# A buffer of gathered rows refilled in four quarters instead of as a whole, in a graph layer on one core

## The chip, the cores and the metric

The kernel runs on one core of one Trainium2 chip. The metric is the device time of one execution in microseconds (us), the median of several runs. All engines of the core (TensorE or PE, VectorE or DVE, ScalarE or ACT, GpSimd or POOL, and SyncE or SP, which here only issues transfers) run their own instruction streams and meet at semaphores.

## The reference

The layer works on N = 8192 nodes with D = 128 features and a dense adjacency matrix of 8192 x 8192 floats (268 MB). Cut to what matters:

```python
h = relu(layernorm(x))
d = 1 / sqrt(sum(A, -1))
z = leaky_relu((d * (A @ (d * h))) @ W1 + b1, 0.1)
S = exp(-sqrt(max(|z_i - z_j|^2, 0) + 1e-10) / 2)      # all pairs of nodes
S = where(rank of S in its row < 4, S, 0)              # the 4 nearest of each node
A2 = S + A
d2 = 1 / sqrt(sum(A2, -1))
out = x + (d2 * (A2 @ (d2 * h))) @ W2 + b2
```

The product with A2 is split: A times w, with w = d2 * (h @ W2), is dense and runs on TensorE; S times w has four entries a row, and is a gather of four rows of w for each node, a multiplication by four weights and a sum.

## The kernel before, in words

**Tiling.** The nodes are cut in 16 slabs of 512 columns (SLAB), each slab in four tiles of 128. The transposed adjacency matrix lies in HBM in blocks of 128 x 2048 floats (1 MB); a slab has 16 such blocks. All blocks go through a ring of four 1 MB slots in SBUF. SP issues the load of a block once PE has freed its slot.

**Passes.** The first pass reads all blocks, sums columns and begins the first product. The second pass reads part of them again for the rest of the product. Then comes the search for the four nearest of every node, and beside it an early part (four blocks a slab) of the last product. The last pass, which the change touches, reads the other 12 blocks of every slab (LAST_QUADS = 12). For each block ACT rounds two halves to a high part (`high_parts`, line 649), DVE subtracts to get the low part (`low_parts`, line 877, two instructions a block), and PE multiplies both (`split_product`, lines 1104, 1105 and 1110). The order on each engine is written out by hand.

**The last pass on DVE.** `last_pass(slab)` (line 1027) goes over the positions 0 to 11. At positions 2 to 5 it also runs `neighbour(slab - 1, 0..3)` (line 992): a multiplication of 128 x 512 gathered values by weights in place (line 999), and a sum over the four neighbours into `near` (line 1002). At positions 8 to 11 it runs the four steps of `output(slab - 1, ...)` (lines 1010, 1013, 1017, 1022). The neighbours of the last slab stand behind the loop.

**The gathers on GpSimd.** `gat` holds the gathered rows of one slab: 4 tiles x 4 neighbours x 128 floats, 1 MB. `gathers(slab)` (line 549) waits until `near_made` says that all four sums of the slab before are taken, copies 16 index columns to `gather_i` (line 553), waits for that copy, and issues 16 indirect transfers of 128 rows each (line 558), all of which raise one semaphore, `gathered`. DVE waits for all 16 before the first `neighbour` of the slab:

```python
if c == 0:
    dve.wait_ge(gathered, slab * (16 * GATHERS) + 16 * GATHERS)
```

On GpSimd the slabs 1 to 15 are a loop of the instruction stream (`pool.Fori`), the first slab stands ahead of it. GpSimd does nothing else in the last pass.

**SP in the last pass.** Between the block loads, in one queue (lines 452 to 463), stand the store of the outputs at position 8, the load of `xs` at position 10 behind a wait for that store, and the load of `part_in` at position 11 behind a wait for PE's transposes.

Of the kernel before, what the change touches and what calls it, by code (L numbers as in the profile page):

```python
# [8 lines left out]
D = 128  # L9
TILES = N // P  # L10
SLAB = 512
SLABS = N // SLAB
QT = SLAB // P
# [16 lines left out]
TOPK = 4  # L30
PADT = 2
# [18 lines left out]
def build(nc, x, at_blocks, w1, b1, w2, b2, out, w_table, hw2_table, partials):  # L50
# [4 lines left out]
    ds = bass.ds  # L55
# [22 lines left out]
    def mults_through(g, pos):  # L78
        return sum(mult for _, mult in order1(g)[:pos + 1])
# [10 lines left out]
    READS3 = SLABS * PART_QUADS  # L90
    assert READS1 % RING == 0 and READS2 % RING == 0 and PART_QUADS == RING == QT
    ADDS = QUADS - 1
    GATHERS = QT * TOPK
    CONSTANTS = 12

    ADD_CREDIT = RING
# [5 lines left out]
    with ctx:  # L102
        def sem(name):
            return ctx.enter_context(nc.semaphore(name))
# [8 lines left out]
        def at(offset, name, shape, dt=f32):  # L113
            return nc.alloc_sbuf_tensor_at(name, shape, dt, offset=offset)
# [27 lines left out]
        gat = at(r4, "gat", [P, QT * TOPK * D])  # L142
# [26 lines left out]
        i_all = at(r6 + 3584, "i_all", [P, PADT + TILES, TOPK], u32)  # L169
        kern = at(r6 + 5120, "kern", [P, TILES, TOPK])  # L170
        gather_i = at(r6 + 6144, "gather_i", [P, QT * TOPK], u32)
# [101 lines left out]
        w_lo_made = sem("w_lo_made")  # L273
        w_stored = sem("w_stored")
        gather_i_made = sem("gather_i_made")
        gathered = sem("gathered")
        near_step = sem("near_step")
        near_made = sem("near_made")
        part_saved = sem("part_saved")
# [10 lines left out]
        def wait_alone(eng, signal, value):  # L290


            eng.wait_ge(signal, value)
            eng.sem_inc(waits_passed, 1)
# [29 lines left out]
        def each_tile(eng, tile):  # L324

            with eng.Fori(0, PART_TILES // 2 + 1) as pair:
                for u in range(2):
                    tile(lambda k, c=0, u=u: pair * (2 * k) + (u * k + c), u)  # L330
            for t in range(PART_TILES + 2, EARLY):
                tile(lambda k, c=0, t=t: t * k + c, t % 2, single=t)
            with eng.Fori(0, EARLY_SLABS) as slab:
                for q in range(QT):
                    tile(lambda k, c=0, q=q: slab * (QT * k) + ((EARLY + q) * k + c), q % 2, slab=slab, q=q)
# [138 lines left out]
        @block.gpsimd  # L474
        def _(pool):
            nc.gpsimd.memset(b2row[:, :], 0.0).then_inc(row0_clear, 1)
            made = [0]

            def constant(ins):

                made[0] += 1
                ins.then_inc(const_made, 1)
                pool.wait_ge(const_made, made[0])

            constant(nc.gpsimd.memset(ident[:, :], 0.0))
            constant(nc.gpsimd.affine_select(out=ident[:, :], in_=ident[:, :], compare_op=ALU.not_equal, fill=1.0,
                                             base=0, pattern=[[-1, P]], channel_multiplier=1))
            constant(nc.gpsimd.memset(ones[:, :], 1.0))
            constant(nc.gpsimd.memset(neg_ones[:, :], -1.0))
            constant(nc.gpsimd.memset(eps_ln[:, :], EPS_LN))  # L490
            constant(nc.gpsimd.memset(eps_dist[:, :], EPS_DIST))
            constant(nc.gpsimd.memset(part_rows[:, :], 0.0))
            for r in (0, 32, 64):
                constant(nc.gpsimd.memset(part_rows[r:r + 1, :], 1.0))
            constant(nc.gpsimd.memset(z_hi[:, N:N + PADT * P].bitcast(f32), 0.0))
            constant(nc.gpsimd.memset(z_lo[:, N:N + PADT * P].bitcast(f32), 0.0))
            assert made[0] == CONSTANTS


            with pool.Fori(0, SLABS) as slab:  # L500
                wait_alone(pool, y_made, slab + 1)
                wait_alone(pool, d_row_ps, slab + TURN)
                nc.gpsimd.tensor_tensor(diag[:, :].rearrange("p (c i) -> p c i", c=QT),  # L503
                                        ident[:, :].unsqueeze(1).to_broadcast([P, QT, P]),
                                        deg[:, ds(slab * QT, QT)].unsqueeze(2).to_broadcast([P, QT, P]),
                                        ALU.mult).then_inc(diag_made, 1)


            pool.wait_ge(d_row_ps, SLABS + TURN)
            for u in range(2):  # L510
                for z2, z in ((z2_hi, z_hi), (z2_lo, z_lo)):
                    zt = z[:, u * P:(u + 1) * P].bitcast(f32)
                    nc.gpsimd.tensor_tensor(z2[:, u, :], zt, zt, ALU.add).then_inc(z2_made, 1)
            pool.wait_ge(sq_lo_made, SLABS)
            for u in range(2):
                nc.gpsimd.memset(top_v[u][:, :], 0.0).then_inc(tops_clear, 1)
                nc.gpsimd.memset(top_i[u][:, :], 0).then_inc(tops_clear, 1)
            pool.wait_ge(tops_clear, 4)

            def tile(at_tile, u, slab=None, q=None, single=None):  # L520

                wait_alone(pool, row_free, at_tile(1, 1))
                for kept, found in ((v_all, top_v), (i_all, top_i)):
                    nc.gpsimd.tensor_copy(kept[:, ds(at_tile(1), 1), :].rearrange("p a k -> p (a k)"),
                                          found[u][:, 0:TOPK]).then_inc(top_saved, 1)
                start = 0
                for i, (size, _, mine) in enumerate(CHUNKS[u]):
                    if mine:
                        wait_alone(pool, score_saved, at_tile(NCHUNKS, i + 1 + 2))
                        part = rows[u][:, start * SLAB:(start + size) * SLAB]  # L530
                        nc.gpsimd.tensor_scalar(part, part, 0.0, None, ALU.min).then_inc(clamped, 1)  # L531
                    start += size

                wait_alone(pool, score_ps, at_tile(NCHUNKS, NCHUNKS))
                for z2, z in ((z2_hi, z_hi), (z2_lo, z_lo)):
                    zt = z[:, ds(at_tile(P, 2 * P), P)].bitcast(f32)
                    nc.gpsimd.tensor_tensor(z2[:, u, :], zt, zt, ALU.add).then_inc(z2_made, 1)

            each_tile(pool, tile)
            for u in range(2):  # L540
                pool.wait_ge(row_free, TILES + 1 + u)
                nc.gpsimd.tensor_copy(v_all[:, TILES + u, :], top_v[u][:, 0:TOPK]).then_inc(top_saved, 1)
                nc.gpsimd.tensor_copy(i_all[:, TILES + u, :], top_i[u][:, 0:TOPK]).then_inc(top_saved, 1)
            pool.wait_ge(top_saved, 2 * (PADT + TILES))


            pool.wait_ge(w_stored, 16 * PARTS)

            def gathers(slab, first):
                if not first:  # L550
                    pool.wait_ge(gathered, slab * (16 * GATHERS))
                    wait_alone(pool, near_made, slab * QT)
                nc.gpsimd.tensor_copy(gather_i[:, :],
                                      i_all[:, ds(slab * QT + PADT, QT), :].rearrange("p a k -> p (a k)")
                                      ).then_inc(gather_i_made, 1)
                wait_alone(pool, gather_i_made, slab + 1)
                for c in range(GATHERS):
                    nc.gpsimd.indirect_dma_start(  # L558
                        gat[:, c * D:(c + 1) * D], None, w_table[:, :],
                        bass.IndirectOffsetOnAxis(ap=gather_i[:, c:c + 1], axis=0)).then_inc(gathered, 16)  # L560

            gathers(0, True)
            with pool.Fori(1, SLABS) as slab:
                gathers(slab, False)


        @block.scalar
# [220 lines left out]
        def _(dve):  # L788
# [202 lines left out]

            def neighbour(slab, c):

                if c == 0:
                    dve.wait_ge(gathered, slab * (16 * GATHERS) + 16 * GATHERS)
                rows_c = gat[:, c * TOPK * D:(c + 1) * TOPK * D]
                g3 = rows_c.rearrange("p (k d) -> p k d", d=D)
                weights = kern[:, ds(slab * QT + c, 1), :].rearrange("p t k -> p (t k)")
                nc.vector.tensor_tensor(g3, g3, weights.unsqueeze(2).to_broadcast([P, TOPK, D]),
                                        ALU.mult).then_inc(near_step, 1)  # L1000
                wait_alone(dve, near_step, slab * QT + (c + 1))
                nc.vector.tensor_reduce(near[:, c * D:(c + 1) * D], rows_c.rearrange("p (k d) -> p d k", d=D),
                                        AX.X, ALU.add).then_inc(near_made, 1)
# [35 lines left out]
            for c in range(QT):  # L1039
                neighbour(SLABS - 1, c)  # L1040
# [200 lines left out]
```

## Time and profile before

| what | value |
|---|---|
| median of 3 runs | 3256.27 us (3252.56 to 3263.77) |
| span of the profiled execution | 3250.5 us |
| the profiled execution's time beside its span | not given on the page; the median lies 5.8 us above the span |
| busy PE / DVE / ACT / POOL, share of the span | 84% / 86% / 50% / 34% |
| HBM traffic | 721.55 MB read, 16.78 MB written, 227 GB/s over the span |
| mean granted TensorE clock | 0.936 |

The span runs from the first to the last instruction of the profiled execution. The shares are averages over stages with different limits; the last pass takes about the last 770 us of the span. Busy shares of DVE and PE in it are lower than in the passes before.

### The profile page before, as it was taken

The numbers are of one execution on the slowest core, as the hardware profiler recorded it, in microseconds if no ns is written. First come the engines' busy times: TensorE is split into PE (matmuls) and PEld (weight loads), VectorE is DVE, ScalarE is ACT, GpSimd is POOL, SyncE is SP. The second block draws the span as 40 slices with busy tenths as digits, with TensorE's granted clock in tenths as the row PEclk, the third lists the DMA queues.
The fourth block names the chain that finished last, engine by engine and source line by source line (L and its number), as shares of the span: only waits on it lengthen the run. The fifth ranks groups of instructions, "written<-read, shape, count | busy, mean of one in ns | idle before, by whom it ended". The sixth has DMA issues, their size and how long they took to land.

```text
span 3250.5 us, 33290 instructions
## 1 busy us (share of the span) xinstructions
PE 2725.0 (84%) x10222; PEld 1819.8 (56%) x10306; DVE 2780.3 (86%) x1596; ACT 1610.2 (50%) x1479; POOL 1106.1 (34%) x701
## 2 busy tenths in 40 slices
PE   2345678899999998888899999999998878877875
PEld 1222233345777776555566666666655656655664
DVE  7988888778988896999999999999994877877876
ACT  1210000002777776666766676676653545545553
POOL 0000000000000003665656566656631445445444
PEclk8677889999999999999999999999999989888988
DMA  9999999998998883000011111121159878778775
GB/s 362 356 364 369 363 374 366 343 343 314 350 349 341 330 307 107 0 0 0 13 68 55 68 55 68 55 71 55 68 185 356 326 287 338 286 286 317 293 296 211
DMA packets 144783, 739.14 MB, mean 227 GB/s; under 512 B 15953, under 2 KB 48978, under 8 KB 60626
## 3 DMA queue, kind: packets, MB, share of 16 engines
q1 hardware_dynamic: 126722, 714.26, 58.0%
q0 software_dynamic: 8192, 16.79, 1.5%
q10 hardware_dynamic: 9808, 7.34, 0.7%
q8 instruction: 30, 0.49, 0.1%
q14 instruction: 31, 0.25, 0.0%
HBM read 721.55 MB, written 16.78 MB: 227 GB/s over the span
## 4 chain that ended last, share of the span: by engine, by line
PE 42%; DVE 23%; DMA 13%; POOL 10%; issue 8%; ACT 3%; SPq 1%; DVEq 0%; POOLq 0%; ACTq 0%
POOL gat L558 10%; DMA ring<-at_blocks 9%; DVE ring_lo L877 7%; PE psum L1070 7%; PE psum L1148 6%; PE psum L1168 5%; PE psum L1169 5%; PE psum L1171 5%; PE psum L1173 5%; DVE top_v L965 4%; DVE acc L846 4%; DVE top_i L967 3%; PE psum L1110 3%; PE psum L1104 2%; PE psum L1105 2%
## 5 line engine op out<-in xcount | busy, mean ns | idle before, releaser
L649 ACT ACTIVATE a_hi<-ring 128x1024 fp32r<-128x1024 f32 x672 | 677.8, 1053 | 425.7 <-PE psum L1110 213.9
L877 DVE TENSOR_TENSOR ring_lo<-ring,a_hi 128x1024 fp32r<-128x1024 f32 x672 | 791.9, 1229 | 91.2 <-ACT a_hi L649 89.4
L531 POOL TENSOR_SCALAR row<-row 128x2048 f32<-128x2048 f32 (+1 forms) x128 | 645.4, 5048 | 148.7 <-ACT row L730 148.7
L846 DVE TENSOR_TENSOR acc<-acc,ring 128x2048 f32<-128x2048 f32 x224 | 513.9, 2294 | 92.4 <-DMA ring<-at_blocks 87.9
L965 DVE MAX8 top_v<-row 128x8 f32<-128x8192 f32 x64 | 555.7, 8682 | 36.7 <-ACT row L717 36.5
L967 DVE FIND_INDEX8 top_i<-top_v,row 128x8 uint32<-128x8192 f32 x64 | 555.8, 8685 | 0.0
L1070 PE MATMUL psum<-ring,hw 128*128 128x512 f32 x896 | 439.1, 646 | 126.4 <-DMA ring<-at_blocks 126.0
L1168 PE MATMUL psum<-z_hi 128*128 128x512 f32 x1024 | 474.2, 463 | 38.0 <-ACT row L730 38.0
L503 POOL TENSOR_TENSOR diag<-ident,deg 128x512 f32<-128x512 f32 x16 | 26.6, 1664 | 1203.3 <-PE psum L1138 1123.2
L1169 PE MATMUL psum<-z_lo,z_hi 128*128 128x512 f32 x1024 | 407.8, 398 | 0.0
L1070 PEld LDWEIGHTS psum<-ring,hw 128*128 128x128 f32 x896 | 180.1, 207 | 374.6 <-issue 286.9
L558 POOL DMA_INDIRECT gat<-w_table,gather_i x256 | 345.4, 1349 | 97.5 <-issue 86.4
L1110 PE MATMUL psum<-ring_lo,w_hi 128*128 128x512 f32 x768 | 254.5, 414 | 146.6 <-DVE ring_lo L877 145.8
L730 ACT ACTIVATE row<-psum,sq_col 128x1536 f32<-128x1536 f32 (+2 forms) x192 | 281.6, 1472 | 185.6 <-PE psum L1173 185.6
L1104 PE MATMUL psum<-a_hi,w_hi 128*128 128x512 f32 x768 | 308.9, 402 | 8.1 <-ACT a_hi L649 8.1
L730 ACT ACTIVATE row<-psum,nsq_col 128x2048 f32<-128x2048 f32 (+1 forms) x128 | 237.5, 1864 | 146.6 <-DVE top_i L967 90.0
L1105 PE MATMUL psum<-a_hi,w_lo 128*128 128x512 f32 x768 | 306.7, 399 | 0.0
L1171 PE MATMUL psum<-z_hi,z_lo 128*128 128x512 f32 x1024 | 289.5, 395 | 0.0
L717 ACT ACTIVATE row<-row 128x1536 f32<-128x1536 f32 (+2 forms) x192 | 267.8, 1412 | 4.1
L1168 PEld LDWEIGHTS psum<-z_hi 128*128 128x128 f32 x1024 | 195.7, 191 | 126.8 <-ACT row L730 55.4
L1173 PE MATMUL psum<-nsq,part_rows 128*128 128x512 bf16 x940 | 258.1, 382 | 5.9 <-issue 0.2
L1110 PEld LDWEIGHTS psum<-ring_lo,w_hi 128*128 128x128 f32 x768 | 147.8, 198 | 192.7 <-DVE ring_lo L877 163.9
(129 smaller groups left out, 3026.6 us busy)
## 6 DMA issues: line engine op xcount, KB each, us to landing
ring<-at_blocks SPq DMA_DIRECT2D x656, 1024.0 KB, 5.4
hw_table<-hw_out ACTq DMA_DIRECT2D x4, 1024.0 KB, 9.5
gat<-w_table,gather_i POOLq DMA_INDIRECT x256
part_in<-partials SPq DMA_DIRECT2D x16, 256.0 KB, 3.6
xs<-x SPq DMA_DIRECT2D x16, 256.0 KB, 6.6
out<-outs SPq DMA_DIRECT2D x16, 256.0 KB, 5.9
w_table<-w_all SPq DMA_DIRECT2D x3, 1024.0 KB, 9.0
partials<-part_out SPq DMA_DIRECT2D x11, 256.0 KB, 5.1
```

Of the source, the lines that this page charges most:

```text
L531: nc.gpsimd.tensor_scalar(part, part, 0.0, None, ALU.min).then_inc(clamped, 1)
L558: nc.gpsimd.indirect_dma_start(gat[:, c * D:(c + 1) * D], None, w_table[:, :], bass.IndirectOffsetOnAxis(ap=gather_i[:, c:c + 1], axis=0)) ...
L649: nc.scalar.activation(a_hi[:, (HALVES * this[2] + hf) % HIGHS, :], ring[:, this[2], hf * HALF:(hf + 1) * HALF], ACT.Copy).then_inc(hi_mad ...
L730: nc.scalar.activation(rows[u][:, start * SLAB:(start + size) * SLAB], bank(4 * upper, size), ACT.Identity if pools else ACT.Relu, scale=1 ...
L846: nc.vector.tensor_tensor(acc[:, :], acc[:, :], ring[:, pos % RING, :], ALU.add).then_inc(added, 1)
L877: nc.vector.tensor_tensor(ring_lo[:, this[2], here], ring[:, this[2], here], a_hi[:, (HALVES * this[2] + hf) % HIGHS, :].bitcast(f32), ALU ...
L965: nc.vector.max(top_v[u][:, :], rows[u][:, :]).then_inc(max_found, 1)
L967: nc.vector.max_index(top_i[u][:, :], top_v[u][:, :], rows[u][:, :]).then_inc(row_free, 1)
L1070: ins = nc.tensor.matmul(dst, hw1[:, q * QT + c, :], ring[:, slot, c * SLAB:(c + 1) * SLAB], start=first and c == 0, stop=last and c == QT ...
L1110: ins = nc.tensor.matmul(dst, v_hi[:, t, :], ring_lo[:, this[2], i:i + SLAB], start=False, stop=last and hf == HALVES - 1 and c == QT // H ...
L1168: nc.tensor.matmul(bank(4 * upper + c), z2_hi[:, u, :], z_hi[:, j], start=True, stop=False)
L1169: nc.tensor.matmul(bank(4 * upper + c), z2_hi[:, u, :], z_lo[:, j], start=False, stop=False)
```

## The change

`gathered` becomes four semaphores, one for each quarter of `gat` (a quarter is what one `neighbour` call reads). GpSimd works quarter by quarter: it waits until the sum of that quarter for the slab before is taken, copies that quarter's 4 index columns, waits for the copy, and issues its 4 gathers. DVE waits in front of each `neighbour` for that quarter's semaphore. The loop over the slabs on GpSimd becomes straight-line code of 64 calls. The number of gathers stays 256; the copies of indices go from 16 to 64.

```diff
-    GATHERS = QT * TOPK
...
-        gathered = sem("gathered")
+        gathered = [sem(f"gathered{c}") for c in range(QT)]
...
-            def gathers(slab, first):
-                if not first:
-                    pool.wait_ge(gathered, slab * (16 * GATHERS))
-                    wait_alone(pool, near_made, slab * QT)
-                nc.gpsimd.tensor_copy(gather_i[:, :],
-                                      i_all[:, ds(slab * QT + PADT, QT), :].rearrange("p a k -> p (a k)")
+            def gathers(slab, c):
+                if slab:
+                    pool.wait_ge(near_made, (slab - 1) * QT + c + 1)
+                quarter = slice(c * TOPK, (c + 1) * TOPK)
+                nc.gpsimd.tensor_copy(gather_i[:, quarter], i_all[:, slab * QT + PADT + c, :]
                                       ).then_inc(gather_i_made, 1)
-                wait_alone(pool, gather_i_made, slab + 1)
-                for c in range(GATHERS):
+                pool.wait_ge(gather_i_made, slab * QT + c + 1)
+                for i in range(c * TOPK, (c + 1) * TOPK):
                     nc.gpsimd.indirect_dma_start(
-                        gat[:, c * D:(c + 1) * D], None, w_table[:, :],
-                        bass.IndirectOffsetOnAxis(ap=gather_i[:, c:c + 1], axis=0)).then_inc(gathered, 16)
-
-            gathers(0, True)
-            with pool.Fori(1, SLABS) as slab:
-                gathers(slab, False)
+                        gat[:, i * D:(i + 1) * D], None, w_table[:, :],
+                        bass.IndirectOffsetOnAxis(ap=gather_i[:, i:i + 1], axis=0)).then_inc(gathered[c], 16)
+
+            for slab in range(SLABS):
+                for c in range(QT):
+                    gathers(slab, c)
...
             def neighbour(slab, c):
 
-                if c == 0:
-                    dve.wait_ge(gathered, slab * (16 * GATHERS) + 16 * GATHERS)
+                dve.wait_ge(gathered[c], slab * (16 * TOPK) + 16 * TOPK)
```

## Rows read from the trace of the kernel before

**Rows 1.** The page's chain of work that ended last: shares by engine, then by line.

```profile
PE 42%; DVE 23%; DMA 13%; POOL 10%; issue 8%; ACT 3%; SPq 1%; DVEq 0%; POOLq 0%; ACTq 0%
POOL gat L558 10%; DMA ring<-at_blocks 9%; DVE ring_lo L877 7%; PE psum L1070 7%; PE psum L1148 6%; PE psum L1168 5%; PE psum L1169 5%; PE psum L1171 5%; PE psum L1173 5%; DVE top_v L965 4%; DVE acc L846 4%; DVE top_i L967 3%; PE psum L1110 3%; PE psum L1104 2%; PE psum L1105 2%
```

**Rows 2.** Waits from 2540 to 3245 us: who waited for whom, total, times, longest.

```profile
POOL gather_i L553 <- DVE near L1002: 317.9, 15, 57.3
...
DVE gat L999 <- DMA gat<-w_table,gather_i: 143.4, 15, 12.4
ACT a_hi L649 <- DMA ring<-at_blocks: 119.2, 120, 3.6
...
DVE ring_lo L877 <- ACT a_hi L649: 18.1, 26, 3.7
```

**Rows 3.** DVE in order of time, one slab: start, length, line, count, [idle before].

```profile
2764.51 0.69 DVE L999 TENSOR_TENSOR gat<-gat,kern 128x512 f32<-128x512 f32 x1 [9.90 <-DMA gat<-w_table,gather_i]
2765.36 1.02 DVE L1002 TENSOR_REDUCE near<-gat 128x128 f32<-128x512 f32 x1 [0.15 <-DVE gat L999]
...
2777.56 1.10 DVE L1002 TENSOR_REDUCE near<-gat 128x128 f32<-128x512 f32 x1
2778.58 6.89 DVE L877 TENSOR_TENSOR ring_lo<-ring,a_hi 128x1024 fp32r<-128x1024 f32 x6
...
2794.00 0.68 DVE L1022 TENSOR_TENSOR outs<-mix,xs 128x512 f32<-128x512 f32 x1
...
2799.78 2.36 DVE L877 TENSOR_TENSOR ring_lo<-ring,a_hi 128x1024 fp32r<-128x1024 f32 x2 [0.55 <-ACT a_hi L649]
2812.12 0.69 DVE L999 TENSOR_TENSOR gat<-gat,kern 128x512 f32<-128x512 f32 x1 [9.98 <-DMA gat<-w_table,gather_i]
```

**Rows 4.** POOL in order of time, the 16 gathers of the same slab.

```profile
2778.92 0.93 POOL L553 COPY gather_i<-i_all 128x16 uint32 x1 [18.37 <-DVE near L1002]
2780.63 1.14 POOL L558 DMA_INDIRECT gat<-w_table,gather_i  x1 [0.78 <-POOL gather_i L553]
2782.08 1.94 POOL L558 DMA_INDIRECT gat<-w_table,gather_i  x1 [0.30 <-issue]
...
2802.13 0.95 POOL L558 DMA_INDIRECT gat<-w_table,gather_i  x1 [0.30 <-issue]
...
2807.13 0.94 POOL L558 DMA_INDIRECT gat<-w_table,gather_i  x1 [0.30 <-issue]
```

**Rows 5.** DVE in order of time, from slab 1 to slab 3 of the last pass.

```profile
2525.37 0.69 DVE L999 TENSOR_TENSOR gat<-gat,kern 128x512 f32<-128x512 f32 x1
...
2561.88 2.36 DVE L877 TENSOR_TENSOR ring_lo<-ring,a_hi 128x1024 fp32r<-128x1024 f32 x2 [0.41 <-ACT a_hi L649]
2573.07 0.69 DVE L999 TENSOR_TENSOR gat<-gat,kern 128x512 f32<-128x512 f32 x1 [8.83 <-DMA gat<-w_table,gather_i]
...
2610.21 2.36 DVE L877 TENSOR_TENSOR ring_lo<-ring,a_hi 128x1024 fp32r<-128x1024 f32 x2 [0.39 <-ACT a_hi L649]
```

**Rows 6.** Windows: length, busy PE, PEld, DVE, ACT, POOL, PEclk, DMA share, GB/s.

```profile
2500.00:2541.00 41.00, 39.23 (x177) 31.74 (x178) 38.55 (x36) 29.65 (x30) 0.91 (x1) 1.00 0.93 360
2733.00:2758.00 25.00, 24.06 (x107) 19.56 (x105) 21.02 (x21) 18.05 (x19) 20.97 (x14) 1.00 1.00 394
2541.50:3212.00 670.50, 522.02 (x2246) 421.25 (x2245) 513.09 (x506) 350.51 (x351) 323.10 (x239) 0.89 0.79 301
...
2763.00:2768.00 5.00, 0.44 (x1) 0.44 (x2) 3.33 (x4) 0.00 (x0) 0.00 (x0) 0.50 0.12 31
```

**Rows 7.** POOL in order of time: the index copy of slab 0, and a paused gather.

```profile
2460.98 0.20 POOL L553 COPY gather_i<-i_all 128x16 uint32<-128x16 uint32 x1 [36.79 <-DMA w_table<-w_all]
...
2656.95 1.92 POOL L558 DMA_INDIRECT gat<-w_table,gather_i  x1 [5.06 <-issue]
```

**Rows 8.** DVE in order of time, the last slab in the loop and what follows it.

```profile
3194.97 0.69 DVE L999 TENSOR_TENSOR gat<-gat,kern 128x512 f32<-128x512 f32 x1 [10.36 <-DMA gat<-w_table,gather_i]
...
3237.49 0.69 DVE L999 TENSOR_TENSOR gat<-gat,kern 128x512 f32<-128x512 f32 x1 [12.36 <-DMA gat<-w_table,gather_i]
...
3242.80 0.68 DVE L999 TENSOR_TENSOR gat<-gat,kern 128x512 f32<-128x512 f32 x1
```

## The prediction

> **What bounds the kernel now.** I read the page's chain of work first, because it says which engine's work ended last and not merely which was busy. GpSimd is busy for only 34% of the span, and yet its gathers are 10% of the chain [rows 1]. An engine that idles most of the time and still stands in the chain is part of a round trip. The waits of the last pass name both ends of it [rows 2]: GpSimd waited 317.9 us, 15 times, for the sum on line 1002 of DVE, and DVE waited 143.4 us, 15 times, for the gathered rows. Two engines wait for each other in turn; neither is full.
>
> One slab in order of time shows the trip closed [rows 3, 4]. The first multiplication starts at 2764.51 and the last sum ends at 2778.66 (2777.56 + 1.10): 14.15 us for four multiplications and sums and the three blocks between them. The index copy starts 0.26 us later. From there to the end of the last gather (2807.13 + 0.94) are 29.15 us. DVE starts the next slab at 2812.12, 4.05 us behind. 14.15 + 0.26 + 29.15 + 4.05 = 47.61 us, and that is the whole distance from 2764.51 to 2812.12: nothing else sets the pace. DVE stood idle for the last 9.98 us of it. From the first such start, 2525.37 [rows 5], to the last in the loop, 3194.97 [rows 8], are 669.6 us for 14 slabs, 47.83 us each.
>
> The windows say how full the rest is [rows 6]. Over those slabs DMA is busy 0.79 of the time at 301 GB/s, and during the wait itself its share falls to 0.12 and the granted TensorE clock to 0.50, the 1.2 GHz level; PE had run 0.44 us of those 5.
>
> **What the change removes.** Quarter 0 of the buffer may be refilled when its own sum is taken, some 12 us before the last one. The round trip becomes one of a quarter: multiplication and sum 1.87 us (2764.51 to 2765.36 + 1.02), 0.26 us to the copy, about 9 us on GpSimd (below), 4 to 6 us to land. Some 17 us fits well inside any slab time in question, so the trip as such no longer counts. What counts is who is full first. I work out a floor for each.
>
> **DVE.** From the first multiplication to the end of line 1022 are 30.17 us (2794.00 + 0.68 - 2764.51), without a gap but the 0.15 us ahead of a sum. Behind it come six low parts, 6.89 us when unhindered [rows 3]. Floor 37.06 us a slab. The three additional waits per slab come in front of work for which the rows have already arrived; I cost them at nothing, as the instruction before each runs 1.1 us and covers its reading. Without that cover, three waits as long as the 0.15 us that the sum waits for the multiplication would be 0.5 us.
>
> **GpSimd.** The gathers are not changed, but they move under DVE's work. With DVE busy, ten gathers from 2782.08 to 2802.13 take 2.005 us each from start to start; with DVE idle, four from 2802.13 to 2807.13 take 1.25 us each [rows 4]. A quarter is a copy and its wait (2780.63 - 2778.92 = 1.71 us), a first gather (1.45 us to the next start) and three more at 2.005: 9.2 us, four quarters 36.7 us. The smaller copy is not in the trace; the one of four times its width took 0.20 us when DVE was idle [rows 7] and 0.93 in the loop, so the width is not what it pays for, and I keep 1.71. Bounds: all at the idle pace, 4 x (1.1 + 5.0) = 24.4 us; all later gathers at the longest start-to-start distance seen beside DVE, 1.97 + 0.30 = 2.27, is 39.9 us. GpSimd thus has no slack to speak of, but also no debt. The straight-line code needs instructions that a loop would have at hand: the one pause of 5.06 us in the loop [rows 7] is what I take as the price of such a fetch, and five of them in 15 slabs are 1.7 us a slab, which the slack of 2.2 us below would just take.
>
> **DMA.** 0.79 x 47.83 = 37.8 us of full DMA work a slab; by bytes, 301 GB/s x 47.83 us = 14.4 MB, at the 394 GB/s of a full window 36.5 us [rows 6]. Floor 36.5 to 37.8 us.
>
> **Putting the floors together.** Three floors lie within 1.3 us of each other, with a ring of only four slots between them, so the slab will be somewhat longer than the highest. The trace has this case once: slab 1 of the last pass had its rows in time. From 2525.37 to the end of its last low part before the next wait (2561.88 + 2.36) are 38.87 us [rows 5], at a DMA share of 0.93 in the windows about it and full clock [rows 6]. The next slab took 39.50 us by the same measure (2573.07 to 2612.57), the later one of rows 3 took 37.63 (2764.51 to 2802.14), but it began with a ring filled during the idle time. I take 38.9 us, the slab that began without such a rest and ran beside about a dozen gathers, and keep 37.1 and 40.0 as bounds. Saved: 14 x (47.83 - 38.9) = 125 us.
>
> **The end.** From the last start in the loop to the end of the span are now 3250.5 - 3194.97 = 55.5 us [rows 8]. After the change the first three refills of 9.2 us start at +2.1 and end at +29.7; DVE then runs out of work at +30.2, so the fourth goes at about the idle pace, 6.2 us, and lands 4 to 5 us later, at +41. From the start of the last multiplication (3242.80) to the end are 7.7 us. 41 + 7.7 = 48.7, saved 6.8; as GpSimd may lag a little, I take 5.
>
> Nothing before 2460 us changes. The first refill starts at 2460.98 with DVE idle [rows 7]; 1.1 + 16 x 1.25 = 21.1 us bring it to 2482, three more copies at 1.71 to 2487, and the rows are wanted at 2525.37 [rows 5]: hidden. **Sum:** 125 + 5 = 130 us. The profiled span goes from 3250.5 to about 3120; the median stood 5.8 us above the span, and the difference taken from 3256.3 gives **3126 us**.
>
> **Rivals.**
> **DVE alone sets the pace** (0.18). The wait for blocks is small today: low parts waited for ACT 18.1 us in the 14 slabs [rows 2], part of it DMA. If the smoother flow removes it, a slab is 37.1 us: 150 + 6.8 = 157 us saved, 3099 us. Against it: ACT waited 119.2 us for blocks [rows 2] although DMA had a fifth of its time free, and that rest goes.
> **GpSimd sets the pace** (0.17). If its cycle stays at 2.27 us a gather and the code fetches are not hidden, 39.9 + 1.7 = 41.6, say 42 us a slab; then DVE's wait stays, at a quarter in the middle, and is 14 x 5.83 = 82 us plus 3 saved: 3171 us. For it: the measured pace of 2.005 was taken with gaps in DVE's work nearby.
> **GpSimd's gathers hold up DVE** (0.04, slower). Today 5 of 16 gathers run in DVE's idle time and the rest delay only themselves. If each of 16 gathers, all now beside DVE, kept it waiting for the 0.95 us that a gather lasts alone, a slab would be 37.1 + 15.2 = 52.3 us, 14 x 4.5 = 63 us longer, less 5: 3314 us. It decides from 0.67 us a gather on, (47.83 - 37.1) / 16. Against it: six low parts beside the gathers' copy and start took 6.89 us, that is 1.15 each, and DVE's 30.17 us had no gap beyond 0.15 us though about eight gathers began in them (two up to 2782.08, then one each 2.005 us) [rows 3, 4]. The Trainium skill (SBUF — State Buffer, section on the two separate sides) speaks for this rival: it says that DVE, in an instruction with two SBUF inputs, and GpSimd share a port pair as an exclusive lock, and that whichever comes second is blocked for the other's whole instruction. By that rule in both directions the sum would be that of this rival; the trace shows the stretching on GpSimd's side (2.005 against 1.25) and none on DVE's.
> **The change doesn't do what it says** (0.02, no change). Were GpSimd's first wait still met only with the last sum, or DVE's first wait only with the last gather, the period would stay 47.8 and the time 3256. The refill of quarter 3 ends last, but DVE wants it 12 us after quarter 0, which is why I give this little.
> Forecast itself: 0.59, own range 3114 to 3142 (38.0 to 40.0 us a slab with the end worth 5).
>
> **How the numbers follow.** The likeliest case gives 3126. The range takes in the DVE floor at the bottom, 3100, and GpSimd's pace of 42 us at the top, 3171; outside lie the slower rival, the unchanged one and the far half of GpSimd's. A measurement of this kernel tells some 0.3% (10 us) from no change. Faster by more: 0.59 + 0.18 + 0.17 = 0.94; within: 0.02; slower: 0.04.
>
> **What the profile after should show.** Index copies 64, four a slab; first multiplications 38 to 40 us apart; DVE's wait for gathered rows down from 143 us to under 30, spread over quarters; GpSimd's wait for sums down from 318 to under 60; a gather's mean near 1.57 us (one of four at 1.15, three at 1.70), as few run beside an idle DVE; DMA share of the last pass 0.92 to 0.97; PE clock 1.00 throughout. The waits of ACT for blocks should stay or grow. I am wrong if the period is over 42 us, if low parts get longer than 1.2 us, or if DVE waits at one quarter for over 3 us a slab.

## The result, and the profile after

The changed kernel took 3130.4 us (median of 4 runs, 3118.43 to 3136.20) against 3259.32 us before (4 runs), a ratio of 0.9602 with a 95% interval of 0.9585 to 0.9620. The forecast was 3126, 4 us lower. A second set of five runs in another session gave 3125.2 us and 0.9570 (0.9542 to 0.9598). The profiled execution took 3136.2 us with a span of 3134.1, at the slow end of its set.

The page of the kernel after, first the busy time of each engine, then the shares of the chain by engine and by line:

```profile
PE 2727.4 (87%) x10306; PEld 1797.9 (57%) x10306; DVE 2783.2 (89%) x1596; ACT 1606.6 (51%) x1479; POOL 1143.2 (36%) x749
...
PE 49%; DVE 23%; DMA 17%; issue 7%; ACT 3%; SPq 1%; DVEq 0%; ACTq 0%
DMA ring<-at_blocks 15%; DVE ring_lo L875 9%; PE psum L1067 9%; PE psum L1145 6%; PE psum L1165 6%; PE psum L1166 6%; PE psum L1168 5%; PE psum L1170 5%; PE psum L1107 4%; DVE top_v L963 4%; DVE top_i L965 3%; PE psum L1101 3%; PE psum L1102 3%; DVE acc L844 2%; ACT a_hi L647 2%
```

The busy times are those of before within some 3 us for PE and DVE: no work went away, only waiting. The chain is the run of work, followed back from the last instruction, that ended last. GpSimd's 10% of the chain [rows 1] are gone, and the block loads went from 9% to 15%. (The lines have moved by a few: 875 is the low part, 996 and 999 are the multiplication and the sum, 552 and 556 the index copy and the gather.)

The waits after, from 2540 to 3130 us, in the form of [rows 2]:

```profile
ACT a_hi L647 <- DMA ring<-at_blocks: 174.7, 139, 3.6
POOL gather_i L552 <- DVE near L999: 131.4, 14, 12.3
...
DVE ring_lo L875 <- ACT a_hi L647: 34.8, 46, 2.8
```

DVE's wait for gathered rows, 143.4 us before, has no row any more. GpSimd's wait for sums fell from 317.9 to 131.4 us; since DVE waits for no rows, it is spare time. (57.3 of the 317.9 us were the one wait for the pass's first sums; the window of after begins behind that wait. Without it GpSimd waited 18.6 us a slab before and 9.4 after.) ACT's wait for blocks grew from 119.2 to 174.7 us, and DVE's for ACT from 18.1 to 34.8.

One slab of DVE after, as [rows 3]:

```profile
2572.10 0.68 DVE L996 TENSOR_TENSOR gat<-gat,kern 128x512 f32<-128x512 f32 x1
2572.94 1.06 DVE L999 TENSOR_REDUCE near<-gat 128x128 f32<-128x512 f32 x1 [0.16 <-DVE gat L996]
...
2585.20 1.09 DVE L999 TENSOR_REDUCE near<-gat 128x128 f32<-128x512 f32 x1
2586.21 6.93 DVE L875 TENSOR_TENSOR ring_lo<-ring,a_hi 128x1024 fp32r<-128x1024 f32 x6
...
2608.24 2.36 DVE L875 TENSOR_TENSOR ring_lo<-ring,a_hi 128x1024 fp32r<-128x1024 f32 x2 [0.57 <-ACT a_hi L647]
2610.52 0.69 DVE L996 TENSOR_TENSOR gat<-gat,kern 128x512 f32<-128x512 f32 x1
```

The multiplication at 2610.52 starts with no idle time in front of it. Beside it, GpSimd's four quarters of that slab, as [rows 4] (each index copy is followed by four gathers):

```profile
2574.07 1.11 POOL L552 COPY gather_i<-i_all 128x4 uint32<-128x4 uint32 x1 [11.57 <-DVE near L999]
2575.45 1.67 POOL L556 DMA_INDIRECT gat<-w_table,gather_i  x1 [0.27 <-POOL gather_i L552]
...
2581.78 0.19 POOL L552 COPY gather_i<-i_all 128x4 uint32<-128x4 uint32 x1
2582.24 1.92 POOL L556 DMA_INDIRECT gat<-w_table,gather_i  x1 [0.27 <-POOL gather_i L552]
...
2589.39 0.36 POOL L552 COPY gather_i<-i_all 128x4 uint32<-128x4 uint32 x1
...
2597.67 0.59 POOL L552 COPY gather_i<-i_all 128x4 uint32<-128x4 uint32 x1
...
2603.95 1.96 POOL L556 DMA_INDIRECT gat<-w_table,gather_i  x1 [0.30 <-issue]
2612.50 1.11 POOL L552 COPY gather_i<-i_all 128x4 uint32<-128x4 uint32 x1 [6.59 <-DVE near L999]
```

The first refill begins 0.07 us after the first sum ends (2572.94 + 1.06), not after the fourth; all four are done at 2605.91 (2603.95 + 1.96), and GpSimd then waits 6.59 us for the next sum.

The window over some 13 slabs, as [rows 6], and the end of the span, as [rows 8], where the last four multiplications follow each other without a wait:

```profile
2547.00:3078.00 531.00, 487.47 (x2136) 376.87 (x2137) 490.26 (x481) 329.21 (x333) 342.06 (x270) 1.00 0.97 363
```

```profile
3089.04 0.69 DVE L996 TENSOR_TENSOR gat<-gat,kern 128x512 f32<-128x512 f32 x1
...
3121.09 0.68 DVE L996 TENSOR_TENSOR gat<-gat,kern 128x512 f32<-128x512 f32 x1
...
3126.43 0.68 DVE L996 TENSOR_TENSOR gat<-gat,kern 128x512 f32<-128x512 f32 x1
```

**The account.** From 2531.44, the first multiplication, to 3089.04, the first one of the last slab in the loop, are 557.6 us, 39.83 a slab against 47.83. That is 14 x 8.00 = 112.0 us. The end is 45.1 us long (3134.1 - 3089.04) against 55.5: 10.4 us. The last pass began 6.1 us later in this execution (2531.44 against 2525.37), which has nothing to do with the change: in the straight-line variant below, equally untouched up to there, the first multiplication stands at 2532.2, and over the variants with the sums at the same positions it stands anywhere from 2522 to 2537 us. 112.0 + 10.4 - 6.1 = 116.3, and the spans differ by 3250.5 - 3134.1 = 116.4.

### The profile page after: what moved, and what is told of

Its sections match the earlier page's. It is cut to its first block, busy times and chain, and to the rows that moved or that the text cites. A ratio compares the mean times of both kernels' runs of the same rounds, so it can differ in the third digit from the quotient of the medians.

```text
span 3134.1 us, 33300 instructions
## 1 busy us (share of the span) xinstructions
PE 2727.4 (87%) x10306; PEld 1797.9 (57%) x10306; DVE 2783.2 (89%) x1596; ACT 1606.6 (51%) x1479; POOL 1143.2 (36%) x749
## 4 chain that ended last, share of the span: by engine, by line
PE 49%; DVE 23%; DMA 17%; issue 7%; ACT 3%; SPq 1%; DVEq 0%; ACTq 0%
DMA ring<-at_blocks 15%; DVE ring_lo L875 9%; PE psum L1067 9%; PE psum L1145 6%; PE psum L1165 6%; PE psum L1166 6%; PE psum L1168 5%; PE psum L1170 5%; PE psum L1107 4%; DVE top_v L963 4%; DVE top_i L965 3%; PE psum L1101 3%; PE psum L1102 3%; DVE acc L844 2%; ACT a_hi L647 2%
## 5 line engine op out<-in xcount | busy, mean ns | idle before, releaser
L875 DVE TENSOR_TENSOR ring_lo<-ring,a_hi 128x1024 fp32r<-128x1024 f32 x672 | 793.4, 1231 | 109.7 <-ACT a_hi L647 106.7
L556 POOL DMA_INDIRECT gat<-w_table,gather_i x256 | 367.8, 1437 | 80.0 <-issue 63.6
L1107 PE MATMUL psum<-ring_lo,w_hi 128*128 128x512 f32 x768 | 247.7, 404 | 40.9 <-DVE ring_lo L875 39.0
L1170 PE MATMUL psum<-nsq,part_rows 128*128 128x512 bf16 x1024 | 277.7, 384 | 0.0
L1101 PE MATMUL psum<-a_hi,y_hi 128*128 128x512 f32 x576 | 235.4, 409 | 8.6 <-ACT a_hi L647 6.6
```

The lines of the kernel that those rows point to most:

```text
L875: nc.vector.tensor_tensor(ring_lo[:, this[2], here], ring[:, this[2], here], a_hi[:, (HALVES * this[2] + hf) % HIGHS, :].bitcast(f32), ALU ...
L1101: nc.tensor.matmul(dst, v_hi[:, t, :], cols, start=first and hf == 0 and c == 0, stop=False)
```

## The experiments

Three questions: which half of the change brings the time, whether the straight-line code has a part in it, and what holds a slab at 39.8 us now. "Period" is the distance between the first sums of two slabs, averaged over 14 slabs of the profiled execution.

**DVE's half alone.** Edit on the kernel before:

```diff
-        gathered = sem("gathered")
+        gathered = [sem(f"gathered{c}") for c in range(QT)]
...
-                    pool.wait_ge(gathered, slab * (16 * GATHERS))
...
-                        ...).then_inc(gathered, 16)
+                        ...).then_inc(gathered[c // TOPK], 16)
...
-                if c == 0:
-                    dve.wait_ge(gathered, slab * (16 * GATHERS) + 16 * GATHERS)
+                dve.wait_ge(gathered[c], slab * (16 * TOPK) + 16 * TOPK)
```

> DVE's half of the change alone: four semaphores and a wait in front of each sum, while GpSimd still refills the whole buffer behind the last sum of a slab. Theory (the whole gain is that the round trip is cut, and what remains is DMA, full at 39.8 us a slab): from one last sum to the next the trip is now 0.3 + about 30 us of gathers + 5.7 us to land + 1.9 us = 38 us, just under the 39.8 us of DMA, so the period stays 39.8 to 40.5 us and only the end costs some 5 us more than in the changed kernel: 3132 to 3145 us, ratio to before 0.960 to 0.966. Rival (the early refill is what counts, a wait split in four is not enough): the period stays over 45 us, over 3220 us.

Measured 3120.9 us, ratio 0.9573 (0.9549 to 0.9597), period 38.5 us. The whole gain is there with GpSimd's order untouched; the rival is out. Time and period are both below what was expected (3132 to 3145 us, 39.8 to 40.5 us a slab): the theory behind it, that a full DMA holds the slab at 39.8 us, was already missed here. DVE does wait for rows, but for very little. From the instructions that touch `gat`, what DVE waited for before them, and then who waited for their results:

```profile
  DMA gat<-w_table,gather_i: 10.6, 11
...
  POOL gather_i L552: 176.9, 15
```

10.6 us in all where it had been 143.4. The second row is GpSimd's wait for DVE's sums, 59.0 us of it in the first of the 15 waits, before the pass's first sums are taken.

**GpSimd's half alone.** Edit on the changed kernel:

```diff
-                dve.wait_ge(gathered[c], slab * (16 * TOPK) + 16 * TOPK)
+                if c == 0:
+                    for g in gathered:
+                        dve.wait_ge(g, slab * (16 * TOPK) + 16 * TOPK)
```

> GpSimd's half of the change alone: each quarter is refilled behind its own sum, but DVE waits for all four quarters ahead of its first. Theory: GpSimd needs 31.8 us for its four quarters from the first sum on and 5.7 us pass until landing, 37.5 us, against the 38 us after which DVE comes back at a period of 39.8; so no wait or one of a microsecond: 39.8 to 41 us a slab, 3130 to 3147 us, ratio 0.960 to 0.966. Rival (the split wait on DVE is what counts): over 3220 us.

Measured 3133.1 us, ratio 0.9622 (0.9597 to 0.9648), period 39.6 us; DVE waited for rows 0.7 us, once. So either half is enough. Each takes enough out of one round trip to bring it under the time that the slab needs anyway, as the two small waits for rows, 10.6 and 0.7 us, show; the second half then has next to nothing left to remove.

**The loop again.** Edit on the changed kernel: slab 0 straight, slabs 1 to 15 in a loop whose waits take a register.

```diff
-            for slab in range(SLABS):
-                for c in range(QT):
-                    gathers(slab, c)
+            for c in range(QT):
+                gathers(0, c, True)
+            with pool.Fori(1, SLABS) as slab:
+                for c in range(QT):
+                    gathers(slab, c, False)
```

> The changed kernel with the gathers of slabs 1 to 15 as a loop of the instruction stream again, as before, instead of straight-line code. Theory: GpSimd idles some 8 us a slab in the changed kernel, so register arithmetic and a longer wait ahead of each first gather are hidden: 3130 us, ratio 0.958 to 0.963. Rival (part of the gain is the straight-line code): at least 10 us slower than the changed kernel, 3140 us or more.

Measured 3132.9 us, ratio 0.9618 (0.9595 to 0.9641), period 39.5 us. The wait between copy and gather is again up to 0.8 us, as before, and DVE never waits for rows.

**Straight-line code alone.** Edit on the kernel before:

```diff
-            gathers(0, True)
-            with pool.Fori(1, SLABS) as slab:
-                gathers(slab, False)
+            for slab in range(SLABS):
+                gathers(slab, slab == 0)
```

> The kernel before with its gathers as straight-line code, buffer and semaphore whole as before. Theory: the round trip loses only the register waits, at most 1 us of 47.8: 3245 to 3259 us, ratio 0.996 to 1.000. Rival (part of the gain is the straight-line code): a ratio under 0.99.

Measured 3259.0 us, ratio 0.9997 (0.9980 to 1.0015), period 47.7 us. With the run before it, the form of the code is out as a cause from both sides. A pause of 4.9 us between two gathers stands in this run too, so straight-line code does not do away with the pauses of [rows 7], and reading them as the price of fetching code, as the prediction did, has no support here. In the changed kernel, straight-line too, no pause between two gathers is longer than 1.0 us, and in the loop of the run before it none is longer than 1.9 us. What the long pauses are stays open.

**A shorter trip in the kernel before.** Edit (and the two waits to match), so that a quarter of the gathered rows is stale from slab 1 on:

```diff
-                for c in range(GATHERS):
+                for c in range(GATHERS if first else GATHERS - 4):
```

> The kernel before with 12 gathers a slab instead of 16 from slab 1 on (the others' rows are stale). Theory of the round trip: the last four gathers run beside an idle DVE at 1.25 us each, so a trip is 5.0 us shorter, 42.8 us, still over the 39 us that DMA needs: 15 x 5.0 = 75 us less, 3183 us, ratio 0.975 to 0.979. Rival (the idle time of before comes from DMA or from a fixed latency): ratio over 0.985.

Measured 3191.1 us, ratio 0.9810 (0.9776 to 0.9843), period 43.45 us. The ratio lies just above the theory's 0.975 to 0.979 and below the rival's 0.985. The trip got 4.4 us shorter (47.83 - 43.45) instead of 5.0. Twelve of the fourteen periods lie between 42.2 and 43.3 us; two are of 48.0 and 46.5. The only two pauses over 3 us between two gathers of this run lie in just those two, the first with a gather of 6.9 us behind it where the median is 1.43:

```profile
2687.21 6.88 POOL L558 DMA_INDIRECT gat<-w_table,gather_i  x1 [5.16 <-issue]
...
3085.42 1.60 POOL L558 DMA_INDIRECT gat<-w_table,gather_i  x1 [5.01 <-issue]
```

So the trip's length follows the number of gathers, as the prediction had it, and the two long periods are the two hitches.

**What holds the slab at 39.8 us.** The first theory was DMA alone, because its share was 0.97. Three runs were to test it. In two of them some blocks of the last pass are loaded by half, and ACT, DVE and PE work on that half twice, so instructions and their sizes stay and only the product's values change. The load's part of the edit, for the first of the two (in the second, `HALVED` is `tuple(range(12))`, all twelve blocks):

```diff
+HALVED = (2, 8)
...
             def reload(slab, pos):
                 slot_free(split3(slab, pos))
+                if pos in HALVED:
+                    sp.dma_start(ring[:, pos % RING, 0:HALF],
+                                 at_blocks[slab, PART_QUADS + pos, :, 0:HALF]).then_inc(block_loaded[pos % RING], 16)
+                    return
                 load(slab, PART_QUADS + pos, pos % RING)
```

> The changed kernel, but of two of the twelve blocks a slab of the last pass only the first half is loaded, and ACT, DVE and PE work on that half twice; instructions and their sizes stay, 1.05 MB of 14.44 a slab are not moved. Theory (the changed kernel is bound by DMA, 0.97 of its share at 363 GB/s): DMA would need 39.8 x 13.39 / 14.44 = 36.9 us, which is at DVE's floor of 37.1, so 37.5 to 38.5 us a slab, 20 to 35 us less in all: 3095 to 3112 us. Rival (DVE's or GpSimd's work with its stalls sets the 39.8 us): 3125 to 3135 us.

Measured 3103.5 us, ratio 0.9531 (0.9498 to 0.9563), period 37.95 us, all as the theory of DMA had it.

> As the run before it, with all twelve blocks loaded by half: 8.2 MB a slab instead of 14.4. Theory: DMA is no limit any more and DVE is next, at its floor of 37.1 us a slab: 14 x 2.7 = 38 us less, and the first two slabs of the pass, which fetch their blocks with nothing prefetched, gain some 10 more: 3080 to 3097 us, with DVE busy without a gap. Rival (GpSimd next, at 36.7 us and more): DVE then waits for gathered rows, and the time stays above 3100 us.

Measured 3092.7 us, ratio 0.9496 (0.9453 to 0.9538), period 37.17 us, again as expected; DVE never waited for rows. The third left out the multiplication by the weights (line 996 and the wait behind it), so that the sums are unweighted:

```diff
-                nc.vector.tensor_tensor(g3, g3, weights.unsqueeze(2).to_broadcast([P, TOPK, D]),
-                                        ALU.mult).then_inc(near_step, 1)
-                wait_alone(dve, near_step, slab * QT + (c + 1))
```

> The changed kernel without the multiplication of the gathered rows by their weights, 4 x 0.68 us of DVE's work a slab. Theory (DMA is full): no time from it in the loop, 3120 to 3132 us, and DVE waits longer for ACT instead. Rival (DVE sets the pace): 14 x 2.7 = 38 us less, 3092 us.

Measured 3099.5 us, ratio 0.9528 (0.9489 to 0.9567), period 37.4 us. Here the theory fell: with all bytes still to be moved, taking 2.7 us of DVE's work away (4 x 0.68) took 2.4 us off the slab. The windows of the two, with the columns of [rows 6], first all blocks by half, then without the weights, and of the latter also three slabs, from first sum to first sum:

```profile
2550.00:3050.00 500.00, 475.76 (x2154) 385.15 (x2154) 490.45 (x486) 340.01 (x338) 351.53 (x267) 1.00 0.70 219
```

```profile
2550.00:3050.00 500.00, 489.68 (x2134) 373.63 (x2133) 456.93 (x429) 330.20 (x335) 340.38 (x272) 1.00 1.00 385
```

```profile
2876.43:2983.07 106.64, 106.00 (x480) 84.68 (x479) 101.96 (x97) 74.02 (x76) 78.76 (x60) 1.00 1.02 402
```

With DMA at 0.70, DVE is busy 490 of 500 us and a slab takes 37.17 us: that is DVE's floor, put at 37.06 in the prediction. With DVE at 457 of 500, DMA stands at 1.00 and carries 385 GB/s, and a slab takes 37.4 us in the mean. That is inside the 36.5 to 37.8 of the prediction, but it is no floor: three slabs in a row took 35.5 us each, at 402 GB/s and the same number of bytes. In these PE was busy for 106.00 of 106.64 us. For PE the prediction worked out no floor; with halved loads it was busy for 476 of 500 us, 35.4 us a slab, so it comes close behind the others, and a busy PE need not be a PE at its peak. Whether DMA or PE held those three slabs is not shown.

The changed kernel is at none of these. It takes 39.8 us although DVE alone would need 37.1, and although the same transfers ran at a mean of 385 GB/s, 6% above its 363, once DVE had less to do. Two or three needs that close to each other don't overlap fully over a ring of four slots; that this is the reason is argued from the runs on both sides and not shown by one. The Trainium skill (SBUF — State Buffer, the section on a bandwidth-pool intuition) gives some 358 GB/s between HBM and a core, worked out there as half of what two cores share. By that figure, as an estimate, 14.4 MB would take 40.2 us and the changed kernel would be at its limit. The run at 385 GB/s over 500 us, on one core, shows otherwise, and the measurement decides.

**Where the 2.4 us come from.** The second theory was uneven demand. DVE wants a block every 4.1 us at the four positions with a sum, every 2.9 at those with an output step and every 2.3 elsewhere; at a slab of 37.4 us DMA brings one every 3.1, and only four slots lie between them. Two runs moved the sums, and the changed kernel and DVE's half were run again beside them. Edit of the first on the changed kernel, and of the second:

```diff
-                    if 2 <= pos < 2 + QT:
-                        neighbour(slab - 1, pos - 2)
+                    if pos < 2 * QT and pos % 2 == 0:
+                        neighbour(slab - 1, pos // 2)
```

```diff
-                    if 2 <= pos < 2 + QT:
-                        neighbour(slab - 1, pos - 2)
+                    if pos == 5:
+                        for c in range(QT):
+                            neighbour(slab - 1, c)
```

> The changed kernel with the four sums of a slab at the positions 0, 2, 4 and 6 of the last pass instead of 2, 3, 4 and 5; nothing else moves. Theory as it now stands (DVE needs 37.1 us and DMA 37.4 us a slab when the other is out of the way; the 2.4 us above that come from DVE's demand being uneven over a ring of four blocks: 4.1 us a block where the sums stand, 2.3 where nothing stands, against 3.1 for DMA): spread over twice the blocks the demand is 3.2 us a block, so most of the 2.4 us goes: 37.7 to 38.8 us a slab, 3098 to 3115 us. Rival (the 2.4 us come from the gathers' small packets slowing the block loads, whatever DVE's order): 3125 to 3135 us.

Measured 3122.2 us, ratio 0.9585 (0.9560 to 0.9610): within the interval of the changed kernel beside it (0.9542 to 0.9598), neither the theory's number nor clearly the rival's. In its profile the period is 38.7 us against 40.0 of the changed kernel beside it, and the last slab costs 4 to 6 us more; DVE waits for no rows in it, the counting just begins two blocks earlier, at position 0 instead of 2. The two profiles don't compare well, though: this one was taken of the fastest of its five executions (3114.71 us), the other of the slowest of its five (3137.58). A small effect on the period is possible; the times don't show it.

> The changed kernel with all four sums of a slab in one lump at position 5 of the last pass: 7.3 us in which DVE frees no block. Theory of the uneven demand: the ring fills and DMA stands still for some 3 us more a slab than now, 41 to 43 us a slab, 3145 to 3175 us. Rival (order does not matter): 3125 to 3135 us.

Measured 3185.0 us, ratio 0.9764 (0.9734 to 0.9794), period 42.5 us. The period was as expected, the time 10 us above: the first sum, three blocks later in the pass, starts 12.1 us later than in the changed kernel beside it, and the stretch behind the fourteen periods is only 2.9 us shorter. The windows of spread and lump, and the waits of the lump:

```profile
2550.00:3050.00 500.00, 474.04 (x2064) 361.79 (x2065) 474.14 (x465) 317.35 (x323) 317.82 (x258) 1.00 1.00 372
```

```profile
2550.00:3050.00 500.00, 435.45 (x1869) 351.65 (x1869) 435.33 (x423) 290.02 (x292) 278.46 (x238) 0.94 0.87 337
```

```profile
ACT a_hi L647 <- DMA ring<-at_blocks: 105.4, 104, 2.0
ACT a_hi L647 <- PE psum L1108: 105.3, 61, 6.2
```

While DVE sums for 7 us it frees nothing; ACT waits up to 6.2 us for PE, and the DMA share over the window falls to 0.87. So unevenness does cost when it is this large. That evening it out brings back the 2.4 us is not shown. A rival was not tested: the trip of a single slot of the ring, from PE freeing it over load, ACT and DVE back to PE. In the changed kernel SP waited for PE before 160 loads of the window, and a load took 7.0 us from issue to landing, where a slab leaves 3.3 us a block:

```profile
SPq L293 <- PE psum L1107: 359.7, 160, 3.8
```

A run with one slot more would tell; there is none.

> The changed kernel once more, beside the others of this call: ratio to before 0.960, 3130 us. It is the yardstick for the other three.

Measured 3125.2 us, ratio 0.9570 (0.9542 to 0.9598), period 40.0 us.

> The wait in quarters alone (GpSimd refills the whole buffer behind the last sum) once more, beside the changed kernel. If the lead of 9 us that it seemed to have is real (its period was 38.8 us against 39.8, its DMA carried 373 GB/s against 363 at the same share), ratio 0.955 to 0.959 and below that of the changed kernel; if it was scatter between sessions, the two are within 4 us of each other.

Measured 3120.6 us, ratio 0.9571 (0.9548 to 0.9593), period 38.5 us. By the times the two are the same. By the profiles DVE's half alone has the shorter period both times, 38.5 and 38.5 against 39.8 and 40.0 (the expectation above says 38.8 for the first; by first sums it was 38.54), and moves more at the same share of DMA. Three of these four profiles were of the slowest execution of their set, the second of DVE's half of the fastest. What the period gives, the rest takes back in part: in the first run of DVE's half the last pass began 5.3 us later than in the changed kernel, and the end, behind a whole last refill, was 5.8 us longer. Its window in the first run, from 2550 to 3080 us:

```profile
2550.00:3080.00 530.00, 490.95 (x2196) 392.48 (x2194) 503.10 (x495) 342.23 (x345) 342.26 (x236) 1.00 0.97 373
```

The queue of the gathers took 8.5% of DMA's time for 14.18 MB in 531 us of the changed kernel (3.18 us a MB) and 7.6% for 14.37 MB in 530 us here (2.80 us a MB). In the second pair it was 3.32 against 2.79, but in the run with the spread sums, also issued a quarter at a time, 2.93. What makes these packets take longer stays open. No variant that computes the same result beat the changed kernel by more than the measurement can tell.

## Why the prediction was right

**The round trip** was read rightly, and it is shown, not only argued: two different edits that each shorten it bring the whole gain, and one that shortens it without touching the rest (twelve gathers) shortens the period by 4.4 of the 5.0 us of the gathers it leaves out. One row beside it was misread. The window of [rows 6] with a DMA share of 0.12 and a granted clock of 0.50 runs from 2763 to 2768 us, and only its first 1.5 us are DVE's wait:

```profile
2755.00:2764.40 9.40, 2.06 (x10) 1.36 (x8) 0.00 (x0) 2.84 (x3) 4.33 (x5) 0.82 0.93 350
```

Over nearly the whole wait, from 2755 to 2764.4 us, DMA stood at 0.93 with 350 GB/s and the clock at 0.82. DMA fell idle only in the wait's last 2.4 us (share 0.67) and beside the work behind it (0.00 from 2764.4 to 2768, the clock at 0.50). No term of the sum rests on this.

**The floors.** DVE: 37.06 forecast, 37.17 measured once its blocks came early. DMA: 36.5 to 37.8 forecast; 37.4 measured in the mean once DVE was relieved, but 35.5 over three slabs, so the 394 GB/s of one full window was not the most that DMA can carry. PE had no floor in the prediction and needed one (35.4 us or less). GpSimd: 36.7 us forecast, 31.8 measured in the slab shown (2574.07 to 2605.91) and 30.5 in the mean of the fifteen. Two prices were too high, and the pauses of 1.7 us a slab did not come. The copy was kept at 1.71 us with its wait; after the change it takes 0.19 to 1.11 us and the wait 0.27. And a gather has a mean of 1.44 us, not 1.57, because what stretches it is not DVE's work as such. DVE's sums have one input in SBUF, its low parts two:

```profile
2577.02 1.07 DVE L999 TENSOR_REDUCE near<-gat 128x128 f32<-128x512 f32 x1 [0.15 <-DVE gat L996]
```

```profile
2577.42 0.94 POOL L556 DMA_INDIRECT gat<-w_table,gather_i  x1 [0.30 <-issue]
```

Of the gathers of the changed kernel, 30 began beside a sum and took 0.94 to 0.95 us each, as long as with DVE idle; the 181 that began beside a low part took 1.59 us in the mean, up to 1.97. The prediction priced every gather by the low parts. The range's upper end, a slab of 42 us paced by GpSimd, was therefore further away than thought.

**The slab.** 38.9 us forecast, 39.83 and 39.96 measured, 0.9 to 1.1 too low. The step that was mis-sized is the choice of one slab, slab 1, as the pattern; its successor took 39.50 by the same measure and came closer. Nothing in the trace told beforehand which of the two was the better one: gathers ran beside both from 14.5 us on. Single slabs of the changed kernel take anything from 37.65 to 41.28 us, so that a single one forecasts the mean to 1 us only by luck. 14 x 0.93 = 13 us of error.

**The end** went the other way: 5 us forecast, 10.4 measured. GpSimd, at some 31 instead of 36.7 us, issued its last gather 31.5 us after 3089.04 and not after 35, and DVE waited for no rows. So the pass itself gave 112.0 + 10.4 = 122.4 us where 130 were forecast.

**How close it came, and why.** The forecast took 130 us off the median of before. By the medians the kernel gained 128.9 us (3259.3 - 3130.4), by the two profiled executions 116.4. The difference is scatter: the span of before, 3250.5 us, belongs to an execution at the fast end of its set (a time is 1.8 to 3.3 us above its span wherever both are listed), the profile of after was taken of the slowest of its four, and its last pass began 6.1 us later. The mechanism held; that the median came out within 4 us of the forecast is in part luck, from the slab and the end erring in opposite directions and from where the medians fell.

**The signs named beforehand.** 64 copies, granted clock 1.00 (over the 531 us window), ACT's growing wait and a DMA share of 0.92 to 0.97 came true. A period of 38 to 40 did too. DVE's wait for rows, put at under 30 us, is nil. GpSimd's wait was put under 60 us and is 131.4, again from its shorter cycle (30.5 instead of 36.7 us). The sign for low parts, 1.2 us, could not tell anything: in the last pass they took 1.216 us before and 1.219 after.

**The rivals.** DVE as the sole pace (37.1 us a slab) needed DMA out of the way, which only the halved loads did. GpSimd as the pace did not occur. Gathers holding up DVE: the mean low part is 1231 ns after and 1229 before (all 672), and beside gathers six of them took 6.93 us against 6.89; so the stretching stays on GpSimd's side, as the rows of before had it, and not on either side alike, as the exclusive lock of the Trainium skill cited in the prediction would have it. That it takes an instruction with two SBUF inputs, as the same section says, the trace bears out: see the sums and low parts above.

## What to carry to other kernels

When an engine with little work stands in the chain of work and two waits point at each other, add up one trip: if it equals the period, the trip is what sets the pace. Here cutting it once, at either end, was enough, because either cut brought it under what the slab needs anyway, and the second cut brought nothing. Before a wait is removed, work out what each of the other engines needs alone, and leave none out. Here two of these needs lay within 1% of each other over a buffer of four slots, and the period came out 3 to 7% above the higher one. A DMA share of 0.97 does not say that DMA is full: compare its GB/s with a run in which the other side is relieved. And before two periods are compared, look where in its set each profiled execution lies.

## What the runs showed of the hardware that was not expected

At a DMA share of 0.97 the changed kernel moved 363 GB/s and DVE's half alone 373; at a share of 1.00 the run with spread sums moved 372, the one without weights 385 and, over three slabs, 402. The share says that packets are under way, not at what pace.

An indirect gather on GpSimd took 0.94 to 0.95 us beside DVE's one-input sums (30 of 30) and with DVE idle, and 1.59 us in the mean beside its two-input low parts (181); the low parts themselves were not longer for it (1.219 us against 1.216). A small index copy on GpSimd cost 0.93 us in the loop of before and mostly 0.19 to 0.6 us behind a gather in the changed kernel, 1.11 us when it followed a sum of DVE; its width was not what it paid for.
